# Low recurrent weights in the second LSTM pass, and a comparison of states at step 18

## The edit

`REDO` goes from 24 to 18, and a new constant `LOWS` is 24. In steps 24 to 31 of the second pass, ScalarE rounds the two halves of the transposed h into `h_hi` and TensorE adds `h_hi` times `wh_lo`, 16 matmuls in a step. In the same steps of the third pass there are no low matmuls and no rounding of g; the first recurrent matmul of each bank starts the bank's sum. The fourth pass has 18 steps, and the third's steps 18 to 31 write the output. The buffer `squares` now shares its place with `h_hi`. The exact computation multiplies g by 1 below step 24 and by 0 from there on.

```diff
@@ -46,7 +46,8 @@
 
-    REDO = 24
+    REDO = 18
+    LOWS = 24
 
@@ -250,7 +251,8 @@
                 y = sb("y", [P, 2, H], F32, mem)
-                squares = sb("squares", [P, HB, P], F32, mem)
+                h_hi = sb("h_hi", [P, HB, P], F32R, mem)
+                squares = h_hi[:, :, :]
                 h_then = v_row[:, :].rearrange("p (b j) -> p b j", b=HB)
...
@@ -519,7 +522,7 @@
                             sp.wait_ge(third.ht_ready, ht_count(s, 1))
-                            sp.wait_ge(third.g_rounded, s + 1)
+                            sp.wait_ge(third.g_rounded, min(s + 1, LOWS))
                             if s < REDO:
@@ -811,7 +814,7 @@
                             act.wait_ge(ph.ht_ready, ht_count(s, 1))
-                            nc.scalar.activation(squares[:], ht[:, j, :, :].bitcast(F32), ACT.Square,
+                            nc.scalar.activation(squares, ht[:, j, :, :].bitcast(F32), ACT.Square,
                                                  accum_out=delta_sq[:, column]).then_inc(ph.guarded, 1)
@@ -850,7 +853,14 @@
 
-                        def second_step(s, i, j, xt=True):
+                        def round_h(s, q):
+                            act.wait_ge(second.ht_ready, ht_count(s, q))
+                            nc.scalar.copy(h_hi[:, pair(q), :], h_turn[q]).then_inc(second.h_rounded, 1)
+
+                        def second_step(s, i, j, xt=True, low=False):
+                            if low:
+                                for q in range(2):
+                                    round_h(s, q)
                             for b in range(HB):
@@ -862,10 +872,11 @@
 
-                        steps(act, 0, L - 2, second_step)
-                        second_step(L - 2, L // 2 - 1, 0, xt=False)
+                        steps(act, 0, LOWS, second_step)
+                        steps(act, LOWS, L - 2, lambda s, i, j: second_step(s, i, j, low=True))
+                        second_step(L - 2, L // 2 - 1, 0, xt=False, low=True)
                         round_g(0, 0, 0)
-                        second_step(L - 1, L // 2 - 1, 1, xt=False)
+                        second_step(L - 1, L // 2 - 1, 1, xt=False, low=True)
 
@@ -879,9 +890,8 @@
                         round_g(1, 0, 1)
-                        steps(act, 0, L - 2, third_step)
-                        for j in range(2):
-                            third_step(L - 2 + j, L // 2 - 1, j, more=False)
+                        steps(act, 0, LOWS - 2, third_step)
+                        steps(act, LOWS - 2, L, lambda s, i, j: third_step(s, i, j, more=False))
 
...
...
@@ -1463,10 +1479,12 @@
 
-                        def recur_all(ph, s, j, turn_first):
+                        def recur_all(ph, s, j, turn_first, free=None):
 
                             def half(q, b, ks=range(2)):
-                                recur(ph, j, q, b, ks=ks)
+                                if free is not None and q == 0 and 0 in ks:
+                                    pe.wait_ge(ph.pre_ready, free + b + 1)
+                                recur(ph, j, q, b, starts=free is not None, ks=ks)
 
@@ -1531,21 +1549,36 @@
 
-                        def second_step(s, i, j):
-                            recur_second(s, j)
+                        def second_step(s, i, j, low=False):
+                            recur_second(s, j, low)
                             lo_ahead(s + 1, 1 - j, second.pre_ready, 4 * s, second.h_ready, 2 * s)
 
-                        def recur_second(s, j):
-                            for q in range(2):
-                                pe.wait_ge(second.ht_ready, ht_count(s, q))
+                        def add_lo_of_h(q, b):
+                            for k in range(2 * q, 2 * q + 2):
+                                pe.matmul(z[:, b, :], h_hi[:, k, :], columns(wh_lo, k, b), start=False, stop=False)
+
+                        def recur_second(s, j, low=False):
+                            pe.wait_ge(second.ht_ready, ht_count(s, 0))
+                            for b in range(HB):
+                                recur(second, j, 0, b)
+                            if low:
+                                pe.wait_ge(second.h_rounded, 2 * (s - LOWS) + 1)
                                 for b in range(HB):
-                                    recur(second, j, q, b)
+                                    add_lo_of_h(0, b)
+                                pe.wait_ge(second.h_rounded, 2 * (s - LOWS) + 2)
+                            pe.wait_ge(second.ht_ready, ht_count(s, 1))
+                            for b in range(HB):
+                                if low:
+                                    add_lo_of_h(1, b)
+                                recur(second, j, 1, b)
 
...
                         second_step(1, 0, 1)
-                        steps(pe, 2, L - 2, second_step)
-                        second_step(L - 2, L // 2 - 1, 0)
-                        recur_second(L - 1, 1)
+                        steps(pe, 2, LOWS, second_step)
+                        pe.wait_ge(lo_ready, 4 * (KC + HB))
+                        steps(pe, LOWS, L - 2, lambda s, i, j: second_step(s, i, j, True))
+                        second_step(L - 2, L // 2 - 1, 0, True)
+                        recur_second(L - 1, 1, True)
 
@@ -1554,20 +1587,25 @@
 
-                        pe.wait_ge(lo_ready, 4 * (KC + HB))
                         third_ahead(0, 0, second.pre_ready, 4 * L - 4, second.h_ready, 2 * L - 2)
 
-                        def third_step(s, i, j):
+                        def third_step(s, i, j, low_ahead=True, free=None):
                             recur_all(third, s, j, lambda: turn_h(third, 1, *((second.h_ready, 2 * L)
                                                                   if isinstance(s, int) and s == 0
-                                                                  else (third.h_ready, 2 * s))))
-                            third_ahead(s + 1, 1 - j, third.pre_ready, 4 * s, third.h_ready, 2 * s)
+                                                                  else (third.h_ready, 2 * s))), free)
+                            if low_ahead:
+                                third_ahead(s + 1, 1 - j, third.pre_ready, 4 * s, third.h_ready, 2 * s)
+                            else:
+                                turn_h(third, 0, third.h_ready, 2 * s + 1)
 
...
                         third_step(1, 0, 1)
-                        steps(pe, 2, L - 2, third_step)
-                        third_step(L - 2, L // 2 - 1, 0)
-                        recur_all(third, L - 1, 1, lambda: turn_h(third, 1, third.h_ready, 2 * L - 2))
+                        steps(pe, 2, LOWS - 2, third_step)
+                        third_step(LOWS - 2, LOWS // 2 - 1, 0)
+                        third_step(LOWS - 1, LOWS // 2 - 1, 1, low_ahead=False)
+                        steps(pe, LOWS, L - 2, lambda s, i, j: third_step(s, i, j, False, 4 * s - 4))
+                        third_step(L - 2, L // 2 - 1, 0, False, 4 * L - 12)
+                        recur_all(third, L - 1, 1, lambda: turn_h(third, 1, third.h_ready, 2 * L - 2), 4 * L - 8)
 
```

More of the change, by code:

```diff
@@ L295, in sinkhorn_lstm @@
                 second.projected = sem("projected")
+                second.h_rounded = sem("h_rounded")
                 cleared = sem("cleared")
@@ L895, in _, with exact_step @@
                         with unsettled(act):
-                            with act.Fori(0, CH * L) as n:
+                            def exact_step(n, low):
                                 act.wait_ge(exact_in, 48 * n + 48)
-                                nc.scalar.copy(g_hi[:, 0, :, :], g_old[:, 0, :, :]).then_inc(exact_g_hi, 1)
+                                nc.scalar.mul(g_hi[:, 0, :, :], g_old[:, 0, :, :], low).then_inc(exact_g_hi, 1)
                                 act.wait_ge(exact_delta, n + 1)
@@ L908, in _ @@
                                 nc.scalar.activation(gates[:, :, 3, :], cell[:], ACT.Tanh).then_inc(exact_squashed, 1)
+                            with act.Fori(0, CH) as p:
+                                with act.Fori(0, LOWS) as s:
+                                    exact_step(L * p + s, 1.0)
+                                with act.Fori(LOWS, L) as s:
+                                    exact_step(L * p + s, 0.0)
                     @block.vector
```

## The program it belongs to

```
x = x + sinkhorn(x, r, c)
xz = einsum('ntd,dk->ntk', x, Wx) + b          # 2 x 2048 x 512 by 512 x 2048
def step((prev_h, prev_c), xz_t):
    ai, af, ao, ag = split(xz_t + prev_h @ Wh, 4)
    next_c = sigmoid(af) * prev_c + sigmoid(ai) * tanh(ag)
    next_h = sigmoid(ao) * tanh(next_c)
x = x + all next_h, scanned over the 2048 positions
```

## Where the time went without the edit

| | us |
|---|---|
| median of 3 runs | 1529.97 (1526.96 to 1531.67) |
| profiled execution, its own time | 1530.49 |
| its span | 1528.7 |
| TensorE matmul busy | 1453.8 (95%) |
| VectorE busy | 991.9 (65%) |
| ScalarE busy | 631.9 (41%) |
| GpSimd busy | 250.3 (16%) |
| mean granted clock of TensorE | 0.984 of full |

### Profiler output for the unedited kernel

The page is one execution under the profiler, slowest core; times in us unless marked ns, Lnnn a source line. Parts: engine busy times, 40 slices in busy tenths (PEclk is TensorE's granted clock), DMA queues, the critical chain, the costliest instruction groups (busy, mean ns, idle before and its releaser), DMA issues.

```text
span 1528.7 us, 33504 instructions
## 1 busy us (share of the span) xinstructions
PE 1453.8 (95%) x11845; PEld 998.9 (65%) x11845; DVE 991.9 (65%) x2483; ACT 631.9 (41%) x1721; POOL 250.3 (16%) x374
## 2 busy tenths in 40 slices
PE   3699999999879999999999999999999999999997
PEld 3544444444457777777788888887777777666664
DVE  7766666666667777776545545555777777744445
ACT  7811010101245555554334334334555555544444
POOL 0011111111212232110222221111111111111111
PEclk8799999999899999999999999999999999999999
DMA  5021111112588888877777777776999997666664
GB/s 234 8 84 41 55 48 48 55 41 62 235 313 303 303 304 305 303 281 275 296 270 275 279 275 278 272 280 253 319 313 322 311 318 274 224 224 239 239 241 149
DMA packets 99968, 342.01 MB, mean 224 GB/s; under 512 B 11358, under 2 KB 11366, under 8 KB 75232
## 3 DMA queue, kind: packets, MB, share of 16 engines
q1 hardware_dynamic: 98352, 331.66, 60.9%
q10 hardware_dynamic: 1584, 9.96, 1.6%
HBM read 183.52 MB, written 157.29 MB: 223 GB/s over the span
## 4 chain that ended last, share of the span: by engine, by line
PE 82%; DVE 9%; DMA 4%; ACT 3%; issue 1%; SPq 1%; POOL 0%; ACTq 0%; DVEq 0%; POOLq 0%
PE z L1461 28%; PE z L1386 11%; PE z L1398 10%; PE z L1449 7%; PE z L1450 7%; PE z L1444 7%; PE z L1578 5%; PE p_s L1438 2%; PE p_b L1438 2%; PE z L1457 2%; DVE gates L1090 2%; DVE gates L1092 1%; DVE w_raw L1085 1%; DVE h L1102 1%; ACT turned L741 1%
## 5 line engine op out<-in xcount | busy, mean ns | idle before, releaser
L1461 PE MATMUL z<-weights,ht 128*128 128x512 f32 x1904 | 487.0, 401 | 3.7 <-DVE weights L1058 2.1
L1461 PEld LDWEIGHTS z<-weights,ht 128*128 128x128 f32 x1904 | 339.5, 188 | 107.4 <-DVE ht L1109 27.4
L804 ACT ACTIVATE gates<-z_old 128x384 f32<-128x384 f32 x256 | 132.0, 516 | 261.9 <-DVE z_old L1074 205.8
L1449 PE MATMUL z<-lows,xt 128*128 128x512 f32 x512 | 205.7, 402 | 0.0
L1450 PE MATMUL z<-weights,xt 128*128 128x512 f32 x512 | 200.2, 391 | 0.0
L1386 PE MATMUL z<-k_part,u_parts 128*3 128x512 bf16 x2976 | 169.5, 379 | 1.9 <-ACT turned L741 1.9
L1398 PE MATMUL z<-turned,v_parts 128*3 128x512 bf16 x2976 | 169.2, 379 | 0.0
L1074 DVE TENSOR_TENSOR z_old<-z,z_old 128x512 f32<-128x512 f32 x128 | 79.5, 683 | 118.3 <-PE z L1461 118.3
L667 POOL TENSOR_TENSOR g_new<-g_old,ht 128x512 f32<-128x512 f32 x54 | 70.2, 1299 | 455.9 <-PE z L1461 455.9
L809 ACT ACTIVATE gates<-cell 128x256 f32<-128x256 f32 x240 | 100.6, 419 | 100.7 <-DVE cell L1097 100.6
L1090 DVE TENSOR_TENSOR gates<-gates,cell 128x256 f32<-128x256 f32 x232 | 98.3, 424 | 54.8 <-ACT gates L805 54.8
(11 more groups left out here) (149 smaller groups left out, 1840.6 us busy)
## 6 DMA issues: line engine op xcount, KB each, us to landing
z_old<-z_scratch SPq DMA_DIRECT2D x88, 1024.0 KB, 4.8
z_scratch<-z_old SPq DMA_DIRECT2D x64, 1024.0 KB, 4.6
z_scratch<-w_raw SPq DMA_DIRECT2D x24, 1024.0 KB, 10.6
g_old<-g_scratch SPq DMA_DIRECT2D x88, 256.0 KB, 3.1
xt_scratch<-xt SPq DMA_DIRECT2D x32, 512.0 KB, 2.9
g_scratch<-g_new SPq DMA_DIRECT2D x56, 256.0 KB, 3.0
turned<-in_x_dram SPq DMA_DIRECT2D x8, 1024.0 KB, 12.0
e_step<-in_x_dram SPq DMA_DIRECT2D x32, 256.0 KB, 2.7
```

Of the source, the lines that this page charges most:

```text
L804: nc.scalar.activation(gates[:, b, 0:3, :], opened[:, 0:3, :], ACT.Sigmoid)
L1449: pe.matmul(z[:, b, :], xt_hi[:, j, k, :], columns(wx_lo, k, b), start=(k == 0), stop=False)
L1461: last = pe.matmul(z[:, b, :], ht[:, j, 2 * q + k, :], columns(wh_hi, 2 * q + k, b), start=(starts and q + k == 0), stop=(q + k == 2))
```

## Timing with the edit

New time over old: 0.9973, so close to no change.

The changed kernel takes 1524.71 us, the median of 20 runs (1519.04 to 1526.9), against 1529.13 us for 20 runs of the kernel before (1526.4 to 1531.67). The ratio is 0.9973, with a 95% interval of 0.9967 to 0.998: faster by 4.4 us, where about 12 us had been forecast. The time lies inside the forecast's range of 1510 to 1530 us, but the gain is 0.27%, just under the 0.3% above which the forecast had put a chance of 0.86; to the band within 0.3% it had given 0.07.

What follows compares the result with a forecast made beforehand. The second pass was taken as bound by TensorE, the third by the chain of gates, cell, h and transposes. 29.1 - 46.1 = -17.0 us gave 1513 us; 5 us for the clock made 1518 us, range 1510 to 1530 us.

Steps and rivals of the forecast that it cites:

- The second pass's 16 more matmuls in each of 8 steps: Second pass, last 8 steps, bound by TensorE: 16 added matmuls cost 3.63 us a step, 29.1 us, all on the path.
- The fourth pass's six steps fewer: Fourth pass: loses 6 steps of 7.69 us, all on the path, a gain of 46.1 us.
- Taking the low matmuls out of the third pass's last 8 steps: Third pass, last 8 steps: saves nothing, only widens TensorE's idle stretch from 0.20 to 3.1 us.
- The clock: Third pass, last 8 steps: granted clock falls as in the prologue (0.72) and gives back 5 us.
- The case of half of each recurrent burst at the lower level: Third pass, last 8 steps: a step grows by 1.8 us, the pass by 14.5 us; a third was counted.
- The strongest way to the slower side: Third pass, last 8 steps: clock at half through whole bursts, 8 x 3.63 us more, 1542 us; slower overall had 0.07.
- The lesser one: The two states no longer agree six steps earlier, which would start the long exact computation; no size given.

## Afterwards

### Why the forecast gain was more than twice the measured one

The forecast was 1518 us, 12 us below the kernel before, made of three terms: the added matmuls, the fourth pass's steps and the clock. The kernel measured 1524.71 us, against 1529.13 us, 4.4 us below. The direction was right, the size was not: one term of the three was mis-sized.

**The second pass's 16 more matmuls in each of 8 steps, said to cost 29.1 us, all on the path: right.** Measured 28.5 us. TensorE had no gap in these steps before, each step grew from 11.40 to 15.02 us, and it has no gap with the new ones either (busy 119.43 of 119.6 us), so the two copies that ScalarE now makes in each step never held it up.

**The fourth pass's six steps fewer, said to bring 46.1 us: right.** Measured 46.0 us in the trace. With 24 steps put back, and everything else left as changed, the stretch from the fourth pass on took 193.0 us again, against 147.0.

**Taking the low matmuls out of the third pass's last 8 steps, said to save nothing: right as long as the clock holds.** In the one step in which it held through the bursts, the step took 8.21 us, against 8.28 with the low matmuls. The chain of gates, cell, h and transposes sets the step, and the low matmuls had stood in a gap.

**The clock, said to give back 5 us: the step that failed.** It gave back 13.3 us, and this is the main cause of the small result. The mechanism was named ahead: without the low matmuls TensorE would idle and its clock fall for part of the burst behind. The case of half of each recurrent burst at the lower level had been worked out as 14.5 us, close to what came, and then only a third of it was counted; nothing in the rows supported the third. The eight steps grew from 66.6 to 79.9 us at a mean granted clock of 0.77; seven of the eight were long (9.64 to 10.77 us). In the two such steps looked at closely the clock falls in the last microsecond of the idle stretch in one, and some 2 us behind it in the other, and rises again within the burst of 14 recurrent matmuls. In the seven long steps this burst takes 4.4 to 5.2 us instead of 3.56, which makes 10.0 us; most of the rest lies in the steps in which the clock falls early, where the transposes and the two matmuls ahead of the burst are slow too (1.22 us instead of 0.73). The steps became longer with their bursts, so the loss lay on the path. With 16 useless matmuls put in each step where the low ones had stood, the clock was 1.00, the eight steps took 66.3 us and the kernel 1509.64 us, 17.5 us below the kernel before beside it: about what the forecast's other two terms make (29.1 - 46.1 = -17.0). With 6 such matmuls in each step, which shorten the idle stretch to 1.56 us, about half of the loss was gone (73.4 us for the eight steps, the kernel 1517.74 us). With the low matmuls of the third pass taken out of the kernel before, and nothing else changed, the kernel took 1543.01 us against 1527.13, slower by 15.9 us with 128 matmuls fewer. The kernel with 16 useless matmuls keeps the new form of the step, so that form isn't what made it longer; the one with the low matmuls taken out keeps the second and fourth pass as they were, so those aren't either.

The prologue, from which the forecast took the idea, would not have given a firm size. There, in bursts of transposes parted by idle stretches, the clock was 0.72 over 30 us in the execution that the forecast read. An estimate made with it afterwards is 3.63 / 0.72 = 5.0 us for a burst of 3.63 us, 1.4 us more in a step and 11 us in eight; with the 1513 us that the forecast had without the clock term, 1524 us. But the same 30 us of the same code had another clock, 0.88, in the profiled execution of the changed kernel (start and end, length, busy time of TensorE's matmuls and weight loads, VectorE, ScalarE and GpSimd, clock, DMA share, GB/s):

```profile
30.00:60.00 30.00, 17.37 (x192) 16.08 (x191) 27.59 (x20) 29.72 (x29) 0.00 (x0) 0.88 0.01 2
```

With 0.88 the same working gives 4 us. That the first estimate comes so near to 1524.71 us is in part luck: this stretch has other bursts and gaps, and one execution doesn't fix its clock.

The Trainium skill's page "TensorE: Matmul & The Clock Gate", in the section "What's actually happening", says that TensorE's clock has two levels, 1.2 and 2.4 GHz, of which the lower one comes with idleness. On the levels the traces agree: windows inside a burst have 0.50, the step that stayed short has 1.00, and a figure such as 0.77 is a mixture. On idleness they agree in these eight steps (0.77 with the gaps, 1.00 with the gaps filled), but not everywhere: from 4 to 16 us of the kernel before TensorE ran no matmul and the granted clock stands at 1.00, and there the measurement decides. The same page's section "HAM oscillation — how this bites in real kernels" describes a kernel whose clock falls again at every tile because the engine waits between short bursts; here that happened in seven of eight steps.

**The strongest way to the slower side, said to be a clock at half through whole bursts and 1542 us: didn't come.** The lower level held for part of a burst, not for all of it. The lesser one, that the two states no longer agree at step 18 and the exact computation starts, didn't come either: from the first transposes of the last step to the end it is 14.8 us, as before.

### What to carry to other kernels

Matmuls that stand in TensorE's waits may be free, and may be what keeps its clock up: before taking them out, ask what the engine does instead, and price the bursts behind the new idle stretch at the lower clock. Where the work is not needed, useless matmuls into a spare bank in its place can still pay, if they fit in the waits (1509.64 against 1524.71 us here; 13 us by the two ratios). A predicted loss whose mechanism is known should stand at the size that its working gives, or as a range, and not at a fraction of it that no row supports; a clock read from one stretch of one execution (0.72, and 0.88 in another) is a weak base for a size.

### What the runs showed of the hardware

- The clock fell late: in the two steps looked at closely, the 2.9 us of idleness had a clock of 1.00 for most or all of their length, and the 0.50 lay for the greater part over the busy burst behind them.
- With an idle stretch of 1.56 us in each step (and one of 0.65 us ahead of the recurrent matmuls) the clock fell in five of eight steps (mean 0.88); with one of 0.20 us it did not (1.00).
- Not every idle stretch lowered it. In the first steps of the first pass of the kernel before TensorE idled 2.46 us ahead of 427.15 us and 2.10 us ahead of 431.39 us, and the clock was 1.00 from 424 to 436 us.
- The falls are not the same from run to run. Over the same 30 us of unchanged prologue the clock was 0.72 or 0.73 in four of the six profiled executions and 0.88 in two. The changed kernel's 20 runs spread over 7.9 us, with mean clocks between 0.970 and 0.978, and its fastest run (1519.04 us) had the highest of them.
